# Setup rows spread by TensorE, and both half projections in a row, in an eight-core decoder layer

**Trace summary.** The page is one execution under the profiler, slowest core; times in us unless marked ns, Lnnn a source line. Parts: engine busy times, 40 slices in busy tenths (PEclk is TensorE's granted clock), DMA queues, the critical chain, the costliest instruction groups (busy, mean ns, idle before and its releaser), DMA issues. The chain is left out here.

```text
span 552.3 us, 11028 instructions; the slowest of 8 cores (544.4 to 552.3 us)
## 1 busy us (share of the span) xinstructions
PE 518.0 (94%) x3785; PEld 395.4 (72%) x3785; DVE 425.2 (77%) x757; ACT 390.7 (71%) x672; POOL 330.4 (60%) x423
## 2 busy tenths in 40 slices
PE   3588999999999999999999999999999899899995
PEld 2568888888888888888888888888887652233562
DVE  3947988899779788977987897898877468585444
ACT  4466979787897978789697969778884236588330
POOL 3352496888669687867977786888667302321000
PEclk9788999999999999999999999999999999799968
DMA  7799987987699798799979898995413215592000
GB/s 211 243 239 304 256 228 164 193 246 181 200 175 242 186 174 256 204 187 196 219 186 190 188 247 187 220 282 138 97 40 96 57 44 141 138 332 94 1 2 9
DMA packets 41875, 96.57 MB, mean 175 GB/s; under 512 B 5851, under 2 KB 17563, under 8 KB 40572
## 3 DMA queue, kind: packets, MB, share of 16 engines
q1 hardware_dynamic: 41820, 95.86, 68.6%
HBM read 93.94 MB, written 1.90 MB: 174 GB/s over the span
## 5 line engine op out<-in xcount | busy, mean ns | idle before, releaser
L909 PE MATMUL half_ps<-h_hi,w_hi 128*128 128x256 f32 x576 | 177.0, 307 | 13.3 <-DVE conv_acc L683 11.4
L909 PE MATMUL half_ps<-h_hi,w_lo 128*128 128x256 f32 x576 | 164.4, 285 | 0.0
L909 PE MATMUL half_ps<-h_lo,w_hi 128*128 128x256 f32 x576 | 164.3, 285 | 0.0
L909 PEld LDWEIGHTS half_ps<-h_hi,w_hi 128*128 128x128 f32 x576 | 111.2, 193 | 27.1 <-DVE conv_acc L683 14.2
L683 DVE SCALAR_TENSOR_TENSOR conv_acc<-half_ps,conv_w,conv_acc 128x255 f32<-128x255 f32 (+2 forms) x240 | 114.2, 479 | 12.5 <-ACT conv_acc L506 6.7
L909 PEld LDWEIGHTS half_ps<-h_lo,w_hi 128*128 128x128 f32 x576 | 111.6, 194 | 0.2 <-issue 0.2
L909 PEld LDWEIGHTS half_ps<-h_hi,w_lo 128*128 128x128 f32 x576 | 111.2, 193 | 0.0
L373 POOL TENSOR_TENSOR m_mat<-m_mat,acs_tok 128x512 f32<-128x512 f32 x64 | 99.3, 1554 | 13.7 <-DMA m_mat<-acs_rows 13.7
L671 DVE TENSOR_TENSOR w_lo<-w_raw,w_hi 128x1024 fp32r<-128x1024 f32 x70 | 97.9, 1399 | 11.1 <-ACT w_hi L481 11.1
L481 ACT CAST w_hi<-w_raw 128x1024 fp32r<-128x1024 f32 x72 | 74.7, 1039 | 4.3 <-DMA w_raw<-in_w_main 4.3
L506 ACT ACTIVATE conv_acc<-half_ps,conv_b,conv_w 128x256 f32<-128x256 f32 x80 | 44.1, 552 | 25.8 <-PE half_ps L909 20.9
(11 more groups left out here) (260 smaller groups left out, 915.9 us busy)
## 6 DMA issues: line engine op xcount, KB each, us to landing
w_raw<-in_w_main SPq DMA_DIRECT2D x72, 512.0 KB, 6.5
m_mat<-acs_rows SPq DMA_DIRECT2D x64, 256.0 KB, 7.7
wo_raw<-in_w_out SPq DMA_DIRECT2D x32, 512.0 KB, 8.4
off_mat<-exp_acs SPq DMA_DIRECT2D x64, 128.0 KB, 7.6
w<-in_w SPq DMA_DIRECT2D x6, 1024.0 KB, 13.6
wo_raw<-in_ctxT SPq DMA_DIRECT2D x1, 1024.0 KB, 12.3
early_space<-in_wq SPq DMA_DIRECT2D x1, 1024.0 KB, 8.4
wo<-in_wo SPq DMA_DIRECT2D x1, 1024.0 KB, 7.8
```

The lines of the kernel that those rows point to most:

```text
L909: ins = nc.tensor.matmul(ps, w[:, p % W_RING, half, k, :], h[:, k, :], start=k == 0 and i == 0, stop=k == KD - 1 and i == 2)
```

**Old kernel.**

| what | value |
|---|---|
| time, median of 3 runs | 555.82 us (551.18 to 557.05) |
| the profiled execution: time, span of the slowest core | 554.39 us, 552.3 us |
| TensorE busy | 518.0 us (94%) |
| VectorE, ScalarE, GpSimd busy | 425.2, 390.7, 330.4 us |
| half projections (L909), three forms | 177.0 + 164.4 + 164.3 us in 3 x 576 products |
| DMA | 96.57 MB, mean 175 GB/s |

**Task.**

```python
h = x * rsqrt(mean(x * x) + EPS) * norm_w
proj = einsum('bsd,od->bso', h, in_proj_w)         # gate | hid, B, C | dt
hBC = silu(causal_conv(hBC, conv_w, conv_b))       # 4 taps
dt = softplus(dt + dt_bias)
A_cs = cumsum(-exp(A_log) * dt, axis=-1)           # within each chunk, per head
L = exp(segsum(Ac))                                # exp(A_cs[i] - A_cs[j]), i >= j
M = einsum('bcihn,bcjhn->bcijh', Ch, Bh) * L
Y_diag = einsum('bcijh,bcjhp->bcihp', M, hid * dt)
Y_off = einsum('bclhn,bchpn,bhcl->bclhp', Ch, prev_states, exp(A_cs))
yg = (Y_diag + Y_off + Dp * hid) * silu(gate)
y = yg * rsqrt(mean_of_group(yg * yg) + EPS) * gnorm_w
out = residual + einsum('bsd,od->bso', y, out_proj_w)
...
```

**Change tried.** Three things. (a) In the setup the rows of acs and of e for tiles 0 and 1 (NEAR = 2) are spread by TensorE: a product with a column of the identity, broadcast, as weights; VectorE subtracts from PSUM, ScalarE copies e; the DMAs for these tiles go. The orders of the setup on SyncE, GpSimd, ScalarE and VectorE change with it: the convolution's constants load after two weight pairs, the first pair's convolutions stand inside the dt chain, a fourth place (y_ps) takes half projection 3, GpSimd splits pair 3 as well and starts after "den", clamps and exponentials of the first tiles stand later. (b) From slot 6 on (IN_ROW) TensorE projects both halves of a pair in a row. (c) From slot 6 on VectorE has the convolution first in its slot.

```diff
+IN_ROW = 6
+NEAR = 2
-POOL_SPLITS = (1, 2)
+POOL_SPLITS = (1, 2, 3)
@@ proj_ps
-            return half_ps[(2 * p + half) % PROJ_BANKS][:, 0:T]
+            m = 2 * p + half
+            if m == PROJ_BANKS:
+                return y_ps[:, 0:T]
+            return half_ps[(m - (m > PROJ_BANKS)) % PROJ_BANKS][:, 0:T]
@@ sync
-            for p in range(RAW_RING):
+            for p in range(2):
                 load_w(p)
             for dst, src in ((conv_w, "conv_w"), (conv_b, "conv_b"), (d_skip, "d_skip"), (gnorm, "gnorm")):
                 sp.dma_start(dst[:], A[src]).then_inc(s_chan, 16)
+            for p in range(2, RAW_RING):
+                load_w(p)
...
-            for i in range(M_RING // 2):
+            for i in range(NEAR, 5):
                 load_rows(i)
...
@@ gpsimd
+            pool.wait_ge(vec_step, V["den"])
             for p in POOL_SPLITS:
 
+                if p == POOL_SPLITS[-1]:
+                    pool.wait_ge(vec_step, V["acs"])
                 pool.wait_ge(w_hi_done, p + 1)
...
-            for i in range(3):
-                row_dif(i)
+            row_dif(2)
@@ scalar
-            split_hi(0)
             for k in range(KD):
 
                 act.wait_ge(vec_step, V["hT%d" % k])
                 nc.scalar.copy(h_hi[:, k, :], hT[k]).then_inc(h_split, 1)
+            split_hi(0)
...
+                        if p == 0:
+                            act.wait_ge(pe_step, E["near_e"])
+                            nc.scalar.copy(off_mat[:, 0:NEAR].rearrange("p i h t -> p (i h t)"), tr_ps[:]
+                                           ).then_inc(act_step, 1)
...
-                if i is not None and k > 1:
-                    for j in range(0 if k == 2 else i, i + 1):
-                        clamp(j)
-                        if k == 2 and j < EXP_TILES:
-                            exps(j, 1)
+                if k == 5 or k == 6:
+                    clamp(2 * k - 6)
+                    clamp(2 * k - 5)
+                elif i is not None and k > 6:
+                    clamp(i)
...
@@ scalar, slot KV_SLOT + 1
                     nc.scalar.copy(early.k_parts[:, 0, :], out_ps[1][:]).then_inc(early.k_part1, 1)
+                    for j in range(EXP_TILES):
+                        clamp(j)
+                    exps(0, EXP_TILES)
@@ vector, dt chain
             step(nc.vector.tensor_tensor(dt_z, dt_e, dt_den, ALU.mult))
+            dve.wait_ge(s_chan, 4 * 16)
+            conv(0, 0, 0, TILES)
             step(nc.vector.tensor_tensor(dt_z2, dt_z, dt_z, ALU.mult))
             step(nc.vector.tensor_scalar(dt_s, dt_z2, LOG1P[-1], None, ALU.mult))
+            conv(1, 0, 1, TILES + GROUPS)
...
@@ vector, slots
+                if k < IN_ROW:
+                    if s == 4:
+                        pair_terms(g)
...
                 p = k - 1
-                if 0 <= p < NPAIRS:
+                if 0 < p < NPAIRS:
...
+                if k >= IN_ROW:
+                    if s == 7 and 1 <= g < GROUPS:
+                        mean(g - 1)
+                    if k + 2 < NPAIRS:
+                        split_lo(k + 2)
+                    i = tile_at(k - 4)
+                    if i is not None:
+                        to_tokens(i)
+                    if s == 4 and g < GROUPS:
+                        pair_terms(g)
+                if k == 2:
...
+                    for j in range(NEAR):
+                        dve.wait_ge(pe_step, E["near"] + j)
+                        own = acs_tok[:, :, 2 * j:2 * j + 2].rearrange("p c h -> p h c").unsqueeze(3)
+                        near_ps = (cb, out_ps[1])[j]
+                        step(nc.vector.tensor_tensor(m_mat[:, j].rearrange("p h (c t) -> p h c t", c=TT),
+                                                     near_ps[:].rearrange("p (h c t) -> p h c t", h=2, c=TT),
+                                                     own.to_broadcast([P, 2, TT, P]), ALU.subtract),
+                             "near" if j == 0 else None)
...
                     mix_heads(i)
+                i = tile_at(k - 5)
+                if i is not None and k >= IN_ROW:
+                    within(i)
...
@@ tensor, slot KV_SLOT
+                    for j in range(NEAR):
+                        for h in range(2):
+                            ins = nc.tensor.matmul((cb, out_ps[1])[j][:, h * T:(h + 1) * T],
+                                                   ident[:, 2 * j + h:2 * j + h + 1].to_broadcast([P, P]), acs,
+                                                   start=True, stop=True)
+                        ins.then_inc(pe_step, 1)
+                    pe.wait_ge(act_step, S["eT"])
+                    for j in range(2 * NEAR):
+                        ins = nc.tensor.matmul(tr_ps[:, j * P:(j + 1) * P], ident[:, j:j + 1].to_broadcast([P, P]), eT,
+                                               start=True, stop=True)
+                    ins.then_inc(pe_step, 1)
                     pe.wait_ge(early.kv_in, 3 * 16)
+                    pe.wait_ge(vec_step, V["near"] + NEAR - 1)
...
@@ tensor, slots
                 if k < NPAIRS:
                     project(k, 0)
+                    if k >= IN_ROW:
+                        project(k, 1)
...
-                if k < NPAIRS:
+                if k < IN_ROW:
                     project(k, 1)
```

More of the change, by code:

```diff
@@ L296, in _ @@
                 sp.dma_start(dst[:], A[src]).then_inc(s_chan, 16)
+            for p in range(2, RAW_RING):
+                load_w(p)
             for dst, src in ((wk, "wk"), (ctxT, "ctxT"), (wv, "wv")):
                 sp.dma_start(dst, A[src]).then_inc(early.kv_in, 16)
+            load_w(RAW_RING)
             sp.wait_ge(vec_step, V["acs"])
             sp.dma_start(acs_rows, acs).then_inc(scratch_out, 16)
-            load_w(RAW_RING)
             sp.wait_ge(scratch_out, 16)
-            for i in range(M_RING // 2):
+            for i in range(NEAR, 5):
                 load_rows(i)
@@ L308, in _ @@
             sp.dma_start(exp_acs, eT).then_inc(scratch_out, 16)
+            load_rows(5)
+            sp.wait_ge(scratch_out, 32)
+            for i in range(NEAR, 4):
+                load_e(i)
             load_w(RAW_RING + 1)
-            for i in range(M_RING // 2, M_RING):
+            load_rows(6)
+            load_rows(7)
+            load_e(4)
+            load_e(5)
+            load_w(RAW_RING + 2)
+            sp.wait_ge(vec_step, V["x_acc"])
+            load_wo(0)
+            load_rows(8)
+            load_e(6)
+            load_w(RAW_RING + 3)
+            load_rows(9)
+            load_e(7)
+            load_w(RAW_RING + 4)
+            for i in range(10, M_RING):
                 load_rows(i)
[L312 to L315, removed]
             for k in range(NPAIRS + LAST):
-                if RAW_RING + 3 <= k + 7 < NPAIRS:
+                if RAW_RING + 5 <= k + 7 < NPAIRS:
                     load_w(k + 7)
@@ L325, in _ @@
                 i = tile_at(k - 2)
-                if k == 0:
-                    sp.wait_ge(vec_step, V["start"])
-                    load_wo(0)
                 if k == KV_SLOT:
@@ L365, in row_dif @@
             def row_dif(i):
-                pool.wait_ge(row_loaded[i % M_RING], 16 * (i // M_RING + 1))
-                if i == 0:
+                pool.wait_ge(row_loaded[i % M_RING], 16 * (i // M_RING + (i % M_RING >= NEAR)))
+                if i == NEAR:
                     pool.wait_ge(vec_step, V["acs_tok"])
@@ L375, in off_matrix @@
             def off_matrix(i):
-                pool.wait_ge(e_loaded[i % OFF_RING], 16 * (i // OFF_RING + 1))
+                if i < NEAR:
+                    pool.wait_ge(act_step, S["near_e"])
+                else:
+                    pool.wait_ge(e_loaded[i % OFF_RING], 16 * (i // OFF_RING + (i % OFF_RING >= NEAR)))
                 pool.wait_ge(cb_off_done, i // U + 1)
@@ L562, in clamp @@
             def clamp(i):
-                act.wait_ge(dif_done, i + 1)
+                if i < NEAR:
+                    act.wait_ge(vec_step, V["near"] + i)
+                else:
+                    act.wait_ge(dif_done, i + 1 - NEAR)
                 at = m_mat[:, i % M_RING].rearrange("p h t -> p (h t)")
@@ L577, in _ @@
                 i = tile_at(k - 1)
-                if i is not None:
-                    silu_gate(i)
-                if k == 1:
+                if k == 2:
                     act.wait_ge(vec_step, V["last"])
@@ L584, in _ @@
                     nc.scalar.activation(eT, acs[:, P:2 * P], ACT.Exp, scale=-1.0).then_inc(act_step, 1)
+                if i is not None:
+                    silu_gate(i)
                 p = k - 2
@@ L666, in _ @@
                                         ).then_inc(h_low, 1)
+            step(nc.vector.tensor_scalar(x_acc[:], x_tok, 2.0, None, ALU.mult), "x_acc", wait=False)
             def split_lo(p):
@@ L780, in _ @@
             dve.wait_ge(act_step, TT + 3)
-            step(nc.vector.tensor_scalar(dt_den, dt_e, 2.0, None, ALU.add))
```

(78 more changed lines are left out.)

**Outcome.** Change in run time: +3.2%.

The changed kernel takes 571.92 us (median, 567.43 to 573.38) against 553.5 us (median of four, 549.92 to 557.05): 1.032 times as long (95% interval 1.022 to 1.042). The profiled execution took 573.23 us, its slowest core 571.2 us.

The account below looks back on a forecast made before the run. TensorE was taken to bind from 60 to 400 us, busy 49.84 of each 50. Setup minus 6 us and 5 to 6 us from fewer switches gave minus 12, so 544 us, 537 to 551 in 8 of 10 cases.

Parts of the forecast that it names:

- the way to slower: Steady part: second half's earlier bank need and unhidden GpSimd and VectorE work cost 0.3 us per tile, 563 us; slower 0.05.
- 12 us of savings: Whole kernel: setup minus 6 us plus 5 to 6 us from fewer switches in the steady part.
- The switch saving: Steady part, TensorE: both halves in a row drop one switch per tile, 0.08 or 0.09 us times 64, 5 to 6 us.
- The setup: Before the steady part: 8 of 8.9 us waits removed, 3 us new costs, about 1 us from the activations' split; minus 6 us.
- The two waits for the convolution: Setup: TensorE waits 5.35 and 3.55 us for VectorE's convolution to free a PSUM bank; 8 of 8.9 us counted as removed.
- 3 us for all new costs: Setup: spreading products (at most about 2.5 us), GpSimd's later start on second pair's weights, K product's wait for the two differences.
- The named risk of the second half: Steady part, TensorE: the second half now needs its bank 1.4 us after the first half's start; part of the 563 us case.

**Why the prediction was wrong.**

Forecast was 544 us, 12 faster than the 555.82 us known then; measured were 571.92 us, 18 slower than 553.5.

**The main cause.** In the new orders three engines wait for each other in a ring. ScalarE's clamp of a tile waits for GpSimd's row difference; the tap of the next pair stands behind the clamp in ScalarE's program. VectorE, with the convolution at the head of its slot, waits for that tap with everything else behind it. GpSimd waits for VectorE's hc and y_tmp ahead of its next row difference. One turn of the ring serves two slots and takes 8.4 us where TensorE needs 11.0 for two slots, so no single turn is too long; what is too long is the chain that hands lateness through a whole group: followed back from TensorE's wait at the group sums it covers 52.19 us, 28.6 on VectorE, 16.6 on ScalarE, 7.1 on GpSimd and none on TensorE. Between 110 and 400 us VectorE waited 33 us for taps, ScalarE 54 us for row differences (3.5 before) and GpSimd 47 us for hc (16 before). A group of eight tiles took 52.18 us instead of 49.49 with the same products on TensorE at full clock. With the clamp alone put one slot later, so that it finds its row difference done, a group took 49.83 us and cores granted 0.98 or more of the clock 544 to 549 us instead of 561 to 566. That edit gives back some 2.35 of 2.7 us per group, or some 17 us in all. The Trainium skill, "PSUM — Partial Sum Buffer", section "Engine vs sequencer instructions", says that the queues of ScalarE, VectorE and GpSimd are strict FIFO; the trace agrees: a tap whose product had ended by 152.9 us started at 156.23, behind a clamp for which ScalarE had stood idle 3.59 us.

**The step that failed: what the wait costs.** The sum of 544 us put the new waits of the slot orders at nothing. The text named them, behind a late VectorE, as the way to slower (0.3 us in each of 64 tiles, 563 us) and gave slower only 0.05. Measured were 2.7 us per group, or 0.34 us per tile, so the size that it named was near; 563 us was still too little because it stood on 12 us of savings, of which under 4 came. The prediction took VectorE's busy time, 43.14 of 50 us, for the measure of the danger. Busy time hardly changed: 42.63 us per group before, 42.13 after, 42.56 with the clamp later. What changed is in which order four engines, each 73 to 97% busy in the changed kernel's groups, hand work to each other. The sum had no line for ScalarE's and GpSimd's order, which the steady part leaves as it was while the two around it move.

**The switch saving: wrong.** Expected were 5 to 6 us, since a half projection that starts behind transposes has its second product 0.20 us behind its first. But that was one side of the switch. Before, transposes to projection took 0.13 us, the next pitch 0.20, and the last product to the products within the tile 0.21: 0.54 in all. Core 6 of the kernel before, where the projection's first two products start at 201.99 and 202.19:

```profile
201.86 0.38 PE L935 MATMUL tr_ps<-ident,hid 128*128 128x128 f32 x2
...
203.39 0.28 PE L909 MATMUL half_ps<-h_hi,w_lo 128*128 128x256 f32 x1
203.60 0.66 PE L956 MATMUL y_ps<-m_mat,hc 128*64 128x128 f32 x8
```

In a row the transposes stand 0.31 us ahead of those products, and two ordinary pitches of 0.12 make it 0.55. Core 5 of the kernel with the clamp one slot later:

```profile
201.07 0.38 PE L992 MATMUL tr_ps<-ident,hid 128*128 128x128 f32 x2
201.38 0.66 PE L1013 MATMUL y_ps<-m_mat,hc 128*64 128x128 f32 x8
```

Even with the clamp one slot later a group took 49.83 us, not under 49.49: two halves in a row bought nothing.

**The setup: right in direction, too large.** Minus 6 us was forecast. The two waits for the convolution (5.35 and 3.55 us) did go; in their place TensorE waits 7.4 us in six waits (with the setup changed alone, core 5, 0 to 60 us; 1.9 us of the last kind stood there before):

```profile
PE tr_ps L978 <- DVE hc L735: 2.8, 1, 2.8
PE out_ps L1053 <- DVE early_space L831: 1.8, 1, 1.8
PE half_ps L951 <- DVE conv_acc L718: 1.6, 3, 0.9
PE half_ps L951 <- DVE w_lo L706: 1.2, 1, 1.2
```

With the setup changed alone the products within the first tile started 4.2 us earlier in the mean, those within the last 3.6 us. The granted clock between 15 and 40 us, where the wait of 5.35 us is gone, was 0.93 to 1.00 on the eight cores instead of 0.75 to 0.87. The sum had counted neither that gain nor these waits; it had 3 us for all new costs. In the kernel with all changes 2.3 to 3.9 us more went between the products of tiles 0 and 3, where the new orders begin (18.1 to 19.6 us against 15.8 with the setup alone); the clamp one slot later did not bring them back, and what does is not tested.

**The named risk of the second half** (it needs its bank 1.4 us after the first half's start) is real: with VectorE's order left as before, TensorE waited for the convolution 47 times in 290 us and a group took 55.7 us. With the convolution first too, no wait of TensorE's products for it is left between 110 and 400 us, and its weight loads wait at most 0.3 us. That is why the two orders belong together; each alone is worse than both.

What stays open: which of VectorE's moves (convolution, split of the weights, the group's terms, the tokens' copy) feeds the ring most, as no run moves the first three one by one; the last 0.35 us per group with the clamp one slot later (TensorE still waits up to 0.4 us once per group ahead of the products within a tile); and why VectorE's new order alone costs even more than both. There the rows point to the split of the weights, late because the second half frees its buffer late; no run isolates it.

**What to carry to other kernels.**

When an instruction moves in one engine's slot, write down for each engine the last thing it waits for ahead of what the others need, and follow the arrows: if they close a ring, lateness can go round it, though no engine is full. Count the slots that one turn serves before comparing it with the bounding engine's work, and put slack into the link that is cheapest to loosen; here one slot for the clamp gave back most of the loss. A stall that shows on the bounding engine (here at the group sums) may be the far end of a ring; moving that instruction moved only the stall. And cost a switch between kinds of product on both of its sides before booking a saving.

**What the runs showed of the hardware.**

GpSimd's sum of squares took 1.73 us where 0.73 is usual, while VectorE's split of the weights ran (151.87 to 153.1); it ended 0.6 us behind it. The Trainium skill, "SBUF — State Buffer", section "SBUF: two separate sides", describes a port pair shared by VectorE and GpSimd, locked for a whole instruction; these rows agree. That extra 1.0 us stands right ahead of the row difference at 153.67, so it is part of the chain of waits. With the new orders the overlaps fell elsewhere: the mean row difference went from 1554 to 1083 ns and the mean off_mat product from 795 to 1136 ns, without any change to either. In the kernel before, the 33 row differences that overlap a split by over 0.3 us took 2.01 us in the mean and the 30 that overlap none 1.07; in the changed kernel 26 off_mat products took 1.73 us beside a split and the 36 that overlap none 0.73.
